# A graph-network kernel with one packed input, x W2 of lane 0 in parts, fewer fillers and a new instruction sequence

## The diff under test

Seven input tensors become one flat tensor, in which each block that one load fetches lies contiguous, in the order of `BLOCKS`. The second half of W2 and then the vector weights follow lane 0's x on the SP queue; the first half of W2 takes the place that the vector weights had on the ACT queue. For lane 0, x W2 is issued by chunk for the 256 main columns, and its two front columns come last. The fillers go from 10, 6, 6 to 8, 3, 3. The sequences of steps on PE, ACT, DVE and POOL are reordered throughout.

```diff
+BLOCKS = ([(f"{what}0_{c}", P, G * P if what == "xt" else D) for c in range(C) for what in ("xt", "w")]
+          + [(f"w1_{c}", P, D) for c in range(C)]
+          + [("wv", P, C * D + COLS), ("xt1", P, C * G * P), ("w2", P, C * D), ("adj0", P, G * P),
...
-def build(nc, x, xT, aT, wraw, wvT, bk, cT, out):
+def build(nc, pack, out):
...
-        WARM = 10, 6, 6
+        WARM = 8, 3, 3
+        blocks, at = {}, 0
+        for name, rows, width in BLOCKS:
+            blocks[name] = pack[at:at + rows * width].rearrange("(p w) -> p w", p=rows)
+            at += rows * width
...
-            for c in range(C):
-                sp.dma_start(l0.xa_t[:, c], xT[0][:, c]).then_inc(xt0_loaded[c], 16)
-            for c in range(C):
-                sp.dma_start(w_raw[:, W_Y2 + c * Y2W + S:W_Y2 + (c + 1) * Y2W], wraw[:, W_Y2 + c * D:W_Y2 + (c + 1) * D])\
-                  .then_inc(chunk_loaded[1][c], 16)
+            load_xt0(0)
+            load_xt0(1)
+            load_w1(1)
+            load_wv()
             load_xt(l1)
...
+            def a_y2_main(t, b, c):
+                has_xa(t)
+                w_high, w_low = (w[:, S:Y2W] for w in weights(W_Y2, Y2W, c))
+                product(t.side[:, b, S:Y2W], (t.xa_hi[:, c, b, :], t.xa_lo[:, c, b, :]), (w_high, w_low), c == 0, c == C - 1)
+
+            def a_y2_s(t, b):
+                for c in range(C):
+                    w_high, w_low = (w[:, 0:S] for w in weights(W_Y2, Y2W, c))
+                    mm = product(t.side[:, b, 0:S], (t.xa_hi[:, c, b, :], t.xa_lo[:, c, b, :]), (w_high, w_low),
+                                 False, c == C - 1)
+                mm.then_inc(y2_mm, 1)
...
             a_xw1(l0, 1, [1])
+            warm(WARM[2])
+            has_weights(1, 0)
+            a_y2_main(l0, 0, 0)
+            a_y2_main(l0, 1, 0)
             start()
+            has_weights(1, 1)
+            a_y2_main(l0, 0, 1)
+            a_y2_main(l0, 1, 1)
             start_bias()
-            warm(WARM[2])
             has_weights(1)
-            a_y2(l0, 0)
-            a_y2(l0, 1)
+            a_y2_s(l0, 0)
+            a_y2_s(l0, 1)
             a_y2(l1, 0)
-            a_xw1(l1, 0)
+            a_y2(l1, 1)
             has_consts()
             a_si(l0)
-            a_y2(l1, 1)
+            a_xw1(l1, 0)
+            a_si(l1)
+            a_xw1(l1, 1)
...
             a_xct(l0)
+            a_xp(l0)
+            a_xp(l1)
+            a_xw1(l3, 1)
+            a_xct(l1)
+            a_rt(l2)
+            a_ty2(l3, 0)
+            a_ty2(l3, 1)
+            a_scores(l0, l1, 0)
+            a_xw0(l2, 0)
+            a_xw0(l2, 1)
             a_rt(l3)
-            a_xp(l0)
-            a_xct(l1)
-            a_xp(l1)
+            a_tz(l2)
+            a_scores(l0, l1, 1)
             a_xw0(l3, 0)
-            a_x1t(l2)
-            a_scores(l0, l1, 0)
             a_xw0(l3, 1)
             a_tz(l3)
...
             def load_first():
                 for c in range(C):
                     part = slice(W_Z + c * D, W_Z + (c + 1) * D)
-                    act.dma_start(w_raw[:, part], wraw[:, part]).then_inc(chunk_loaded[0][c], 16)
-                act.dma_start(wv_cols[:], wvT).then_inc(wv_loaded, 16)
+                    act.dma_start(w_raw[:, part], blocks[f"w0_{c}"]).then_inc(chunk_loaded[0][c], 16)
+                part = slice(W_Y2 + S, W_Y2 + Y2W)
+                act.dma_start(w_raw[:, part], blocks["w1_0"]).then_inc(chunk_loaded[1][0], 16)
```

More of the change, by code:

```diff
@@ L305, in load_xt, with load_xt0, load_w1, load_wv @@
             def load_xt(t):
-                sp.dma_start(t.xa_t, xT[t.n]).then_inc(xt_loaded[t.n], 16)
+                sp.dma_start(t.xa_t.rearrange("p c b n -> p (c b n)"), blocks[f"xt{t.n}"]).then_inc(xt_loaded[t.n], 16)
+            def load_xt0(c):
+                sp.dma_start(l0.xa_t[:, c].rearrange("p b n -> p (b n)"), blocks[f"xt0_{c}"]).then_inc(xt0_loaded[c], 16)
+            def load_w1(c):
+                part = slice(W_Y2 + c * Y2W + S, W_Y2 + (c + 1) * Y2W)
+                sp.dma_start(w_raw[:, part], blocks[f"w1_{c}"]).then_inc(chunk_loaded[1][c], 16)
+            def load_wv():
+                sp.dma_start(wv_cols[:], blocks["wv"]).then_inc(wv_loaded, 16)
             def load_x(t):
-                sp.dma_start(t.xa, x_dram[t.n]).then_inc(x_loaded[t.n], 16)
+                sp.dma_start(t.xa.rearrange("p b d -> p (b d)"), blocks[f"x{t.n}"]).then_inc(x_loaded[t.n], 16)
             def load_adj(t):
-                sp.dma_start(t.adj, aT[t.n]).then_inc(adj_loaded[t.n], 16)
+                sp.dma_start(t.adj.rearrange("p b n -> p (b n)"), blocks[f"adj{t.n}"]).then_inc(adj_loaded[t.n], 16)
             def store(t):
@@ L740, in _ @@
             a_xw0(l0, 0)
-            a_si(l1)
-            a_xw0(l0, 1)
             a_ty2(l0, 0)
             a_ty2(l0, 1)
-            a_xw1(l1, 1)
+            a_ty2(l1, 0)
+            a_ty2(l1, 1)
             a_rt(l0)
+            a_xw0(l0, 1)
             a_xw0(l1, 0)
+            a_rt(l1)
             a_tz(l0)
+            a_xw0(l1, 1)
             a_y2(l2, 0)
             a_y2(l2, 1)
-            a_ty2(l1, 0)
-            a_ty2(l1, 1)
-            a_xw0(l1, 1)
+            a_tz(l1)
+            a_y2(l3, 0)
+            a_si(l2)
             a_xw1(l2, 0)
-            a_rt(l1)
-            a_si(l2)
+            a_x1t(l0)
             a_xw1(l2, 1)
-            a_y2(l3, 0)
             a_y2(l3, 1)
-            a_tz(l1)
-            a_x1t(l0)
+            has_weights(3)
+            a_xpt(l0)
             a_ty2(l2, 0)
             a_ty2(l2, 1)
+            a_x1t(l1)
             a_xw1(l3, 0)
-            has_weights(3)
-            a_xpt(l0)
             a_xpt_lo(l0)
-            a_xw1(l3, 1)
-            a_rt(l2)
             a_si(l3)
[L771 to L776, removed]
             a_xpt(l1)
@@ L780, in _ @@
             a_xct(l0)
+            a_xp(l0)
[8 more added lines that the diff above has]
+            a_xw0(l2, 1)
             a_rt(l3)
-            a_xp(l0)
-            a_xct(l1)
-            a_xp(l1)
+            a_tz(l2)
+            a_scores(l0, l1, 1)
             a_xw0(l3, 0)
-            a_x1t(l2)
-            a_scores(l0, l1, 0)
             a_xw0(l3, 1)
             a_tz(l3)
[L790 to L795, removed]
+            a_x1t(l2)
             a_xht(l0, 0)
             a_xht(l0, 1)
-            a_xpt(l3)
-            a_xh(l0)
-            a_xpt_lo(l3)
+            a_xpt(l2)
             a_xht(l1, 0)
             a_xht(l1, 1)
+            a_xpt_lo(l2)
+            a_xh(l0)
+            a_x1t(l3)
+            a_xh(l1)
+            a_xp(l2)
+            a_xpt(l3)
+            a_xpt_lo(l3)
+            a_xct(l2)
+            a_xp(l3)
             a_xct(l3)
-            a_xh(l1)
-            a_xp(l3)
             b_x2t(l0)
@@ L836, in _ @@
             b_qkv_lo(l2, 1)
[L837 to L844, removed]
             has_weights(6)
             c_s2(l0)
+            b_x2t(l3)
+            c_ak(l2)
             c_s2_lo(l0)
+            b_qkv(l3, 0)
+            c_wt(l2)
+            c_h2(l0)
+            b_qkv_lo(l3, 0)
             c_ax(l1)
-            c_h2(l0)
+            b_qkv(l3, 1)
+            b_qkv_lo(l3, 1)
             c_h1(l1)
@@ L857, in _ @@
             c_s3(l0, 1)
+            c_wt(l3)
+            c_s3(l0, 0)
+            c_s3_lo(l0, 0)
+            c_s2(l1)
+            c_s3_lo(l0, 1)
+            c_s2_lo(l1)
             c_ax(l2)
-            c_s2(l1)
-            c_s2_lo(l1)
+            c_h2(l1)
+            c_out(l0, 0)
             c_h1(l2)
-            c_s3_lo(l0, 0)
             c_h1_lo(l2)
-            c_s3_lo(l0, 1)
-            c_out(l0, 0)
-            c_h2(l1)
+            c_s3(l1, 1)
+            c_out(l0, 1)
+            c_ax(l3)
             c_s2(l2)
-            c_ax(l3)
-            c_s3(l1, 0)
             c_s2_lo(l2)
@@ L872, in _ @@
             c_h1_lo(l3)
-            c_out(l0, 1)
+            c_s3(l1, 0)
             c_h2(l2)
-            c_s3(l1, 1)
             c_s3_lo(l1, 0)
+            c_s3_lo(l1, 1)
             c_s2(l3)
             c_s2_lo(l3)
+            c_out(l1, 0)
             c_s3(l2, 0)
-            c_out(l1, 0)
-            c_s3_lo(l1, 1)
+            c_s3_lo(l2, 0)
             c_h2(l3)
-            c_s3_lo(l2, 0)
             c_out(l1, 1)
+            c_out(l2, 0)
             c_s3(l2, 1)
+            c_s3_lo(l2, 1)
             c_s3(l3, 0)
-            c_s3_lo(l2, 1)
-            c_out(l2, 0)
             c_x3(l3, 0)
@@ L1037, in _ @@
             split_weights(0, 0)
+            split_weights(0, 1)
             xa_hi(l0, [1])
-            split_weights(0, 1)
             split_weights(1, 0)
             split_weights(1, 1)
+            split_weights(1, 2)
             xa_hi(l1)
-            split_weights(1, 2)
             split_weights(2)
-            xa_hi(l2)
-            a_y2(l0)
             a_xw1(l0)
             bias_hi(0)
+            a_y2(l0)
             a_y2(l1)
+            xa_hi(l2)
+            xa_hi(l3)
             a_exp(l0)
```

(207 more changed lines are left out.)

33 lines of the change are left out of this document (14 added, 19 removed).

## The computation

```python
# layer 0 (A = adj)
e = leaky_relu(sj[:, None, :] + si[:, :, None] + ab)        # sj, si = (X @ Wv + bv) @ aw halves
T = (A * exp(e)) / (sum(A * exp(e), -1) + 1e-12)
x = layernorm(x + relu(X @ Wk[0] + T @ X @ Wk[1] + T @ T @ X @ Wk[2] + sum(bk)))
# layer 1, 8 heads of 32
Xp = x @ Wp + bp;  attn = tanh(A * ((Xp @ C.T) @ Xp.T));  x = layernorm(x + relu(attn @ Xp))
# layer 2
w = softmax over nodes of sum(A * (q @ k.T) / 8, -1);     x = layernorm(x + w * (x @ W_v.T))
# layer 3, three graph convolutions
h = relu(A @ (x @ W1) + b1);  h = relu(A @ (h @ W2) + b2);  x = layernorm(x + A @ (h @ W3) + b3)
```

## Where the time went without the edit

| what | before |
|---|---|
| median of 3 runs | 114.71 us (114.67 to 114.91) |
| the profiled execution's time | 115.27 us |
| its span, slowest core | 113.4 us (cores 112.1 to 113.4) |
| PE busy | 105.2 us, 93% |
| DVE busy | 83.2 us, 73% |
| ACT busy | 63.8 us, 56% |
| POOL busy | 15.9 us, 14% |
| DMA packets | 5462, 6.35 MB |

### Its profile

One profiled execution on the slowest core, in us unless ns is written; L12 is line 12 of the kernel. 1 busy time (PEld: TensorE's weight loads), 2 busy tenths in 40 slices (PEclk: granted clock), 3 DMA queues, 4 the chain that ended last, 5 costly groups with the idle time before them and its releaser, 6 DMA issues.

```text
span 113.4 us, 2481 instructions; the slowest of 8 cores (112.1 to 113.4 us)
## 1 busy us (share of the span) xinstructions
PE 105.2 (93%) x944; PEld 97.1 (86%) x944; DVE 83.2 (73%) x228; ACT 63.8 (56%) x144; POOL 15.9 (14%) x38
## 2 busy tenths in 40 slices
PE   5989999999999999979988789999999999999950
PEld 5979999999999998968867667899999999999920
DVE  0041655799888844997899999999897875258992
ACT  2453361725824174877951993357578688777310
POOL 7000000020020020020202002220302020013370
PEclk9999999999999999999999999999999999999999
DMA  2989988700000000000000000000000000001234
GB/s 35 254 251 307 294 251 195 233 7 0 3 6 0 0 0 6 0 0 3 6 0 0 6 0 0 0 3 6 0 0 0 0 6 0 0 0 45 78 108 139
DMA packets 5462, 6.35 MB, mean 56 GB/s; under 512 B 838, under 2 KB 4166, under 8 KB 5452
## 3 DMA queue, kind: packets, MB, share of 16 engines
q1 hardware_dynamic: 5020, 5.68, 17.1%
q10 hardware_dynamic: 432, 0.53, 1.8%
HBM read 5.16 MB, written 1.05 MB: 55 GB/s over the span
## 4 chain that ended last, share of the span: by engine, by line
PE 76%; DVE 11%; ACT 4%; DMA 4%; issue 2%; POOL 1%
PE ps L413 6%; PE ps L392 5%; PE ps L397 5%; PE ps L371 5%; PE ps L393 5%; PE ps L372 5%; PE ps L373 5%; DVE space L1291 4%; DMA space<-in_xT 4%; PE ps L678 3%; PE ps L422 3%; PE ps L482 3%; PE ps L406 3%; PE ps L424 3%; PE ps L576 3%; PE ps L430 3%
## 5 line engine op out<-in xcount | busy, mean ns | idle before, releaser
L1510 POOL TENSOR_TENSOR rs<-mv,neg_half 128x2 f32<-128x2 f32 (+1 forms) x20 | 13.7, 687 | 94.3 <-DVE mv L1190 94.2
L371 PE MATMUL ps<-w_hi,split 128*128 128x256 f32 (+1 forms) x48 | 15.2, 316 | 0.3 <-DVE w_lo L1153 0.3
L392 PE MATMUL ps<-w_lo,split 128*128 128x256 f32 (+1 forms) x48 | 14.1, 312 | 0.0
L372 PE MATMUL ps<-w_lo,split 128*128 128x256 f32 (+1 forms) x48 | 13.7, 286 | 0.0
L373 PE MATMUL ps<-w_hi,split 128*128 128x256 f32 (+1 forms) x48 | 13.6, 284 | 0.0
L393 PE MATMUL ps<-w_hi,split 128*128 128x256 f32 (+1 forms) x48 | 13.4, 298 | 0.0
L1200 DVE TENSOR_SCALAR space<-space,mv,rs 128x256 f32<-128x256 f32 x30 | 11.0, 405 | 1.7 <-POOL rs L1510 1.6
L934 ACT ACTIVATE space<-ps 128x512 f32<-128x512 f32 x16 | 9.3, 599 | 4.1 <-PE ps L576 2.0
L1181 DVE BATCH_NORM_STATS2 stats<-space 128x6 f32<-128x256 f32 x30 | 11.4, 417 | 0.2
L397 PE MATMUL ps<-w_hi,split 128*128 128x256 f32 (+1 forms) x48 | 10.5, 317 | 0.0
L1165 DVE TENSOR_TENSOR split<-ps,split 128x512 fp32r<-128x512 f32 x12 | 8.2, 686 | 3.1 <-ACT split L934 2.9
(11 more groups left out here) (100 smaller groups left out, 236.4 us busy)
## 6 DMA issues: line engine op xcount, KB each, us to landing
w_raw<-in_wraw SPq DMA_DIRECT2D x5, 256.0 KB, 7.3
space<-in_x SPq DMA_DIRECT2D x4, 256.0 KB, 6.0
out<-space SPq DMA_DIRECT2D x8, 128.0 KB, 1.7
space<-in_xT SPq DMA_DIRECT2D x3, 256.0 KB, 6.7
space<-in_aT SPq DMA_DIRECT2D x4, 128.0 KB, 6.9
w_raw<-in_wraw SPq DMA_DIRECT2D x1, 384.0 KB, 6.6
wv_cols<-in_wvT ACTq DMA_DIRECT2D x1, 262.5 KB, 6.1
w_raw<-in_wraw ACTq DMA_DIRECT2D x2, 128.0 KB, 4.6
```

Of the source, the lines that this page charges most:

```text
L371: pe.matmul(dst, left[1], right[0], start=start, stop=False, skip_group_check=True)
L372: pe.matmul(dst, left[0], right[1], start=False, stop=False, skip_group_check=True)
L392: pe.matmul(dst, hi[:, c, b, :], w_low, start=start and c == 0, stop=False, skip_group_check=True)
L1510: pool.tensor_tensor(t.rs[n][:, part], t.mv[n][:, part, 1], neg_half[:, part], ALU.pow)\
```

## Forecast, written ahead of the run

PE was taken to set the time, busy 105.2 us of a 113.4 us span. From 114.7 us, about 0.5 in front and 0.5 in the middle came off, giving 113.7 us, range 112.5 to 115.2.

## Measured

Change in run time: +0.71%.

Over 7 executions the changed kernel took 116.4 us (115.19 to 118.44) against 114.91 us (114.67 to 115.81) before. The ratio is 1.0071, 95% interval 1.0037 to 1.0105: slower. The medians of all executions differ by 1.3%.

A forecast was written before the change was run, and what follows sets the result against it.

The forecast's parts named there:

- 0.5 us off in front: Kernel's front: fewer fillers save about 1.5 us, twelve small matmuls and waiting cost some; nets 0 to 0.8 us.
- 0.5 us in the middle: From 45 to 70 us, where PE idles 2.3 us: the new order gives 0.3 to 0.8 us less idle.
- Twelve small matmuls at 0.06 to 0.1 us each: Lane 0's x W2, split into 256-column and two-column parts: the added small matmuls cost an estimated 0.7 to 1.2 us.
- Six fillers fewer in the second and third groups: Front: these groups cover no DMA wait of their own length; three fillers each instead of six save about 1.5 us.
- Two fillers fewer in the first group: Front: this group only covers the wait for the first rows of x and W_Z, so removal gives nothing.
- The new sequence: Middle: lanes 2 and 3's first-layer products go between score turns, lanes 0 and 1 closer; 0.3 to 0.8 us less idle.
- The wait for the first load: Start of the kernel: the DMA wait of 4.22 us should stay within 0.2 us despite the packed input.
- The rival that was named: PE pauses before 9 us, continues slowly; vector weights late, holes among scores: 115.3 us; chance of slower 0.20.

## Afterwards

### Why the prediction was wrong

The forecast was 113.7 us, faster, in a range of 112.5 to 115.2 us. The kernel took 116.4 us, ratio 1.0071 (1.0037 to 1.0105).

The sum took 0.5 us off in front and 0.5 us in the middle. With the old front put back (all fillers, lane 0's x W2 whole, the vector weights loaded first) and the packed input and new sequence kept, the kernel took 113.94 us, 0.9 us less than before; so the middle and the input gave more than their 0.5 us, and the changed front cost 2.5 us where it was to give 0.5. Two parts of that are measured. With lane 0's twelve two-column products made wide in the changed kernel it took 115.36 us: 1.0 us of the 2.5 goes with the narrow products. The other 1.4 us is what the changed front costs with wide products, at a ratio to before of 1.0020 (0.9996 to 1.0043).

**The main cause of the time above that of before: the narrow products lower TensorE's clock.** Splitting lane 0's x W2 puts twelve matmuls of two columns, behind four more, in front of lane 1's x W2. On some cores the granted clock then falls from 1.00 to 0.50, from the 2.4 to the 1.2 GHz level: in the two falls traced within 0.8 us of them, for some 3.4 us, with PE busy all the while. The mean clock was under 0.988 in 13 of 56 core spans, against 3 of 304 before. With the twelve issued 258 columns wide instead, same count and place, it was 7 of 96 and the median time went from 116.40 to 115.36 us; with them issued twice it was 40 of 40, at 119.84 us. The time is that of the slowest of eight cores: in five of seven executions that was a core with a mean clock of 0.970 or less.

The Trainium skill, page "TensorE: Matmul & The Clock Gate", section "What's actually happening", says that the clock is throttled by default, that activity releases it, and that it knows two levels, half and full. The trace agrees on the levels, 0.50 and 1.00. Here a PE that was busy in every record still lost its clock: the busy column reads the same for a two-column matmul and for a 258-column one.

**Twelve small matmuls at 0.06 to 0.1 us each.** This is the step that failed: their own time was their only term, and the clock behind them was put at nothing, without a reason. Their own time was mis-sized too. They stand 0.11 us apart, 1.4 us in all from 11.57 to 12.99 us on core 7, hardly less than 256-column ones at 0.12; the rows of before already had eight two-column records 0.10 us apart. The Trainium skill, same page, section "LDWEIGHTS (loading the stationary operand)", puts a weight load at its columns over 1.2, 107 ns for 128 columns as an estimate; the trace's 0.11 us agrees. On the three cores at 111.5 or 111.6 us lane 1's x W2 starts at 12.93 to 12.99 us; before it started at 12.33 to 13.78 us, median 12.75. So even on undisturbed cores the front gave nothing.

**Six fillers fewer in the second and third groups, which compute nothing, give about 1.5 us.** Right on a core that nothing disturbs: with the fillers back in the changed kernel the median core took 113.05 us, against 111.5 us on an undisturbed one without them. Wrong for the slowest core, as they covered waits. With fewer of them PE paused up to 1.58 us for W2 in the changed kernel, and 1.83 and 2.18 us on one core each of two trials. In those two a fall began some 1.6 to 1.9 us after the pause had ended, with eight two-column products of the weight columns in between; which of the two began it is not shown, and the core that paused 1.58 us kept its clock. In two of the changed kernel's seven executions a core fell to a mean of 0.956, with spans of 116.6 and 116.7 us. With the fillers back and the narrow products kept, none of 40 core spans was below 0.971. With few fillers and the products wide, none of 96 was below 0.962. So the deepest falls appeared only with both; with the fillers back and the products wide 1 of 96 was under 0.988.

**Two fillers fewer in the first group give nothing.** True of a gain, wrong about the cost. In the profiled execution four of the eight cores then paused 1.0 to 1.1 us before their first product, and two of these kept the slow spacing, 0.21 us instead of 0.12, until 9.6 and 10 us. Before, the last core was fast at 7.4 us. Those two cores took 113.1 and 113.4 us with no low clock in their records, where undisturbed ones took 111.5. This shows again on two cores with the products made wide, at 113.3 and 114.2 us. Late starts and pauses are thus where the 1.4 us lies that keeps the kernel with wide products level with before rather than faster; putting all eight fillers back removes the pauses behind the first product and nearly all falls, but then every core pays for the twelve added matmuls and the time is 115.59 us.

**The new sequence takes 0.3 to 0.8 us of idle time out of the middle.** Right. PE's idle time from 45 to 60 us fell from 0.95 to 0.29 us on core 7, and the fastest cores took 111.5 us instead of 112.1. The whole gain with the old front was a little larger, 0.9 us, at a ratio of 0.9913 (0.9880 to 0.9946). The wait for the first load, forecast to stay, went from 4.22 to 4.00 us in the chains of the two slowest cores.

**The rival that was named** had the direction and part of the mechanism: a pause with slow matmuls after it, at 115.3 us. It held the late start but not the fall of a clock that was already up, and it blamed also late vector weights, for which no core of the changed kernel's trace waits, and the new order, which gains.

What stays open: how the 0.9% is shared between packed input and new sequence; whether a pause alone can begin a fall, as every fall traced in the front has two-column records ahead of it; why only some of the cores that pause before their first product start late; and why four fillers of ones around the narrow products gave more deep falls (six of 40 core spans at 0.957 or less) than none did.

### What to carry to other kernels

A filler may be holding the clock and not only bridging a wait; before removing one, look at each core's granted clock and at the spacing of equal matmuls, and take neither from the slowest core's page alone. Price a few columns peeled off a wide product like the wide product itself: the narrow part costs nearly the time of the wide one, 0.11 against 0.12 us here, and it can be followed by a halved clock. Where the metric is the slowest of eight cores, judge a change by how often any core is struck: here the fastest cores gained 0.6 us, 111.5 against 112.1, while the kernel lost 1.5 us.

### What the runs showed of the hardware that was not expected

- A core whose PE is busy in every window can drop from a granted clock of 1.00 to 0.50. With 28 two-column records in a row the mean clock was under 0.988 in 40 of 40 core spans, with 16 in about a fifth (13 of 56, and 8 of 40 with all fillers).
- The granted clock reads 1.00 from time zero although the first matmuls run at half pace: equal 256-column matmuls stood 0.21 us apart until 10 us on core 2 of the changed kernel, and 0.12 us later. The late start shows in the spacing alone.
- A fall lasted about 3.4 us when wide products of data followed, and about 10 us, from 11.4 to 21.6 us, on the one traced core where the narrow products and fillers of ones ran at the lower level.
